# Four graph layers on one core: sorted edges folded in the middle into two chains, one 128x512 scan a tile, and a new order of gathers and scatters in the last layer

## What was changed

The list of edges is folded in the middle. Edges 0 to 12499 lie on partitions 0 to 63 in order, edges 24999 down to 12500 on partitions 64 to 127, so each half is a chain of its own that runs over all 25 tiles. One scan of 128x512 takes both a tile's way forward; its start is the last column of the tile before, read where it lies. Only the destination that the fold cuts in two needs both halves: after the last tile `meet` swaps the last columns and combines them. The way back writes in place and reads its start where it lies. The 300 padding edges of each chain stand in the first tile, so that tile, and no longer the last, is short. The two stages with `pass_back` have their VectorE program unrolled. In the last stage all 25 backward scans run first, gathers land in XS, a tile's output is written over its gathered rows, and GpSimd issues seven tiles of gathers, then one tile of gathers and one of scatters in turn.

```diff
-        def seg_scan(dve, T, k, V, F, m, op0, op1):
-            dve.tensor_tensor_scan(F[0:64, :], m[0:64, :], V[0:64, :], car[0:64, :], op0, op1).then_inc(T("scan0"), 1)
-            dve.wait_ge(T("scan0"), k)
-            dve.tensor_copy(car[64:128, :], F[0:64, HW - 1:HW]).then_inc(T("mid_carry"), 1)
-            dve.wait_ge(T("mid_carry"), k)
-            dve.tensor_tensor_scan(F[64:128, :], m[64:128, :], V[64:128, :], car[64:128, :], op0, op1).then_inc(T("scan1"), 1)
-            dve.wait_ge(T("scan1"), k)
-            dve.tensor_copy(car[0:64, :], F[64:128, HW - 1:HW]).then_inc(T("next_carry"), 1)
-            dve.wait_ge(T("next_carry"), k)
+        def meet(dve, S, F, flag, op0, op1, done):
+            for lo in (0, 64):
+                dve.tensor_copy(swap[64 - lo:128 - lo, :], F[lo:lo + 64, HW - 1:HW]).then_inc(S("swapped"), 1)
+            dve.wait_ge(S("swapped"), 2)
+            dve.scalar_tensor_tensor(F[:, HW - 1:HW], swap[:, :], flag, F[:, HW - 1:HW], op0, op1).then_inc(done, 1)
+
+        def seg_scan(dve, S, s, par, k, V, m):
+            F, start = W[par][7], car[:, :]
+            if not is_tile(s, 0):
+                older, turn = tile_before(par, k)
+                dve.wait_ge(S(f"summed{older}"), turn)
+                start = W[older][7][:, HW - 1:HW]
+            ins = dve.tensor_tensor_scan(F, m, V, start, A.mult, A.add)
+            if is_tile(s, NS - 1):
+                ins.then_inc(S("chain_end"), 1)
+                dve.wait_ge(S("chain_end"), 1)
+                meet(dve, S, F, crossing, A.mult, A.add, S(f"summed{par}"))
+            else:
+                ins.then_inc(S(f"summed{par}"), 1)
...
+        def pass_back(dve, S):
+            def stage(T, s, par, k):
+                yield 0
+                r, start = (NS - 1) - s, car[:, :]
+                if not is_tile(s, 0):
+                    older, turn = tile_before(par, k)
+                    dve.wait_ge(S(f"back{older}"), turn)
+                    start = XD[:, bass.ds((r + 1) * HW, 1)]
+                x = at(XD, r)[:, ::-1]
+                dve.tensor_tensor_scan(x, at(MORE, r)[:, ::-1], x, start, A.mult, A.add).then_inc(S(f"back{par}"), 1)
+            return stage
...
-                pass_back(dve, S4, lambda stage: nodes_vector(dve, S4, NODES, (2, stage)))
+                zero_carry(dve, S4)
+                nodes_vector(dve, S4, NODES, (2, pass_back(dve, S4)), unrolled=True)
...
-                gather(0)
-                gather(1)
-                for s in range(0, NS - 1, 2):
-                    for par in range(2):
-                        if s + par + 2 < NS:
-                            gather(s + par + 2)
-                    for par in range(2):
-                        scatter(s + par)
-                scatter(NS - 1)
+                ahead = 7
+                for s in range(NS + ahead):
+                    if s < NS:
+                        gather(s)
+                    if s >= ahead:
+                        scatter(s - ahead)
...
-                    downward(T, k, at(XS, r), at(MORE, r), at(XD, r), car, A.mult, A.add, "back")
+                for s in range(NS):
+                    r = (NS - 1) - s
+                    x = at(XD, r)[:, ::-1]
+                    if s:
+                        dve.wait_ge(S6("back"), s)
+                    dve.tensor_tensor_scan(x, at(MORE, r)[:, ::-1], x, XD[:, (r + 1) * HW:(r + 1) * HW + 1] if s else car[:, :],
+                                           A.mult, A.add).then_inc(S6("back"), 1)
...
-                    downward(T, k, MX, NEG, P[4 * par][:, ::-1], top, A.add, A.max, "max")
+                    ins = dve.tensor_tensor_scan(MX, NEG, P[4 * par][:, :], start, A.add, A.max)
```

More of the change, by code:

```diff
@@ L131, in of, with tile_before, is_tile @@
     return lambda name: S(f"{name}{par}")
+def tile_before(par, k):
+    return 1 - par, k - 1 + par
+def is_tile(s, n):
+    return isinstance(s, int) and s == n
 def settle(eng, sem):
@@ L257, in filled, with landed, first_col @@
         def filled(s):
[L259 to L265, removed]
+            return [j for j in range(8) if s * HW + (j // 2 + 1) * 128 > PAD]
+        LACK = 16 * (8 - len(filled(0)))
+        def landed(par, k, passes=1):
+            return (k * 128 - (LACK if par == 0 else 0)) * passes
+        def first_col(s):
+            return PAD if is_tile(s, 0) else 0
         def gather_ends(pool, s):
@@ L541, in norm_dve @@
             dve.wait_ge(T("rstd"), k)
[L543 to L546, removed]
+            if free:
+                dve.wait_ge(T(free), 16 * k)
+            dve.tensor_tensor(rows(W[par][6] if into is None else into), rows(norm_bank(par, far)[:, :]), per_row(small[:, par, 16:24]), A.mult).then_inc(T("emb"), 1)
         def back_dve(dve, T, s, par, k, step=1, bank=None):
@@ L936, in edge @@
                     bank = ends_bank(par, 0), ends_bank(par, 1)
-                    hi, n_cols = (64, LASTC) if isinstance(s, int) and s == NS - 1 else (128, HW)
+                    lo = first_col(s)
                     yield 1
@@ L1089, in _ @@
                 link(dve.tensor_scalar(place, place, 8.0, None, A.mult))
-                for i, n in enumerate((-1022.0, -7.0, 1022.0)):
+                link(dve.tensor_tensor(place, place, upper, A.add))
+                for i, n in enumerate((-1022.0, 1016.0)):
                     link(dve.scalar_tensor_tensor(place, part(i), n, place, A.mult, A.add))
@@ L1290, in build @@
         own_bank = lambda par: P[4 * par + 1]
-        whole = lambda s, last: not (isinstance(s, int) and s == last)
+        tile_of = lambda side, s: (s, (NS - 1) - s)[side]
         with nc.Block() as block:
@@ L1797, in stream @@
+                    if is_tile(s, NS - 1):
+                        ins.then_inc(S6("chain_end"), 1)
+                        dve.wait_ge(S6("chain_end"), 1)
+                        meet(dve, S6, MX, no_crossing, A.add, A.max, T("max"))
+                    else:
+                        ins.then_inc(T("max"), 1)
+                    dve.wait_ge(T("max"), k)
+                    dve.tensor_scalar(MB, MX, b2, None, A.add).then_inc(T("b2"), 1)
                     dve.wait_ge(T("b2"), k)
-                    dve.tensor_scalar(FIN, MX, -FMAX, FMAX, A.max, A.min).then_inc(T("clipped"), 1)
+                    dve.tensor_scalar(FIN, MB, -FMAX, FMAX, A.max, A.min).then_inc(T("clipped"), 1)
@@ L1805, in stream @@
                     dve.wait_ge(T("out3"), k)
[L1806 to L1809 removed]
+                    dve.tensor_tensor(W[par][4], Z0, at(XD, s), A.add).then_inc(T("u"), 1)
+                pipelined(dve, S6, None, stream, lambda T, s, par, k: norm_dve(dve, T, s, par, k, None, at(XS, s)), unrolled=True)
@@ L1811, in _ @@
             @block.tensor
             def _(pe):
-                for par in range(2):
-                    pe.sem_inc(S6(f"slot_free{par}"), 1)
                 def stream(T, s, par, k):
```

294 lines of the change are left out of this document (139 added, 155 removed).

## What the kernel has to compute

```python
# layer 1
src_diff = segment_sum(h_src - h_dst, dst, num_segments=n_nodes)
h_diff = segment_sum(src_diff[src] * gate, dst, num_segments=n_nodes)
out = relu(h_diff @ W_ffn.T + b_ffn)
# layer 2
a = z_src @ blk[0] + z_dst @ blk[K] + ex @ w_e + (terms of the 2nd and 3rd moments of z)
w = softmax of leaky(a) over the edges of one dst
out = segment_sum(w[:, None] * (z_src + ez), dst)
# layer 3: the same with 4 heads, and a loop at every node
# layer 4
h = relu(concat([x_i, x_j - x_i]) @ W1 + b1)
out = segment_max(h @ W2 + b2, dst); 0 where there is none
# between them
x = layernorm(x + layer(x))
```

## The kernel as it stood

| what | value |
|---|---|
| time, median of 3 runs | 2555.21 us (2548.3 to 2556.74) |
| span of the profiled execution | 2554.8 us |
| VectorE (DVE) busy | 1851.8 us, 72% of the span |
| TensorE (PE) busy | 1394.2 us, 55% |
| GpSimd (POOL) busy | 1432.5 us, 56%, 1382 instructions |
| ScalarE (ACT) busy | 793.7 us, 31% |
| DMA | 174.84 MB, 68 GB/s over the span |

### Profiler output for the unedited kernel

How to read it: one execution, slowest core, us unless ns; L and a number is a source line. 1 busy time by engine, 2 the same in 40 slices (tenths; PEclk the granted TensorE clock), 3 DMA queues, 4 the chain that set the end, 5 groups by cost and what they waited for, 6 DMA issues and landing times. The chain is left out here.

```text
span 2554.8 us, 26153 instructions
## 1 busy us (share of the span) xinstructions
PE 1394.2 (55%) x5938; PEld 846.9 (33%) x5938; DVE 1851.8 (72%) x3875; ACT 793.7 (31%) x1636; POOL 1432.5 (56%) x1382
## 2 busy tenths in 40 slices
PE   2433434434667578786577677735888542424232
PEld 1333333332344344433244454411333221212121
DVE  3877777776888868886688699976888675555543
ACT  1222322222655545554122355521232110101010
POOL 6777777744777477772000677720000277777776
PEclk9565555566987889998699799966988775556655
DMA  5433333331222233331011344420000011111010
GB/s 173 123 111 106 106 110 90 110 97 55 74 72 74 65 87 88 95 90 54 20 44 43 101 128 128 126 60 20 27 27 31 26 23 24 24 23 24 22 23 13
DMA packets 120403, 174.84 MB, mean 68 GB/s; under 512 B 36128, under 2 KB 42382, under 8 KB 120340
## 3 DMA queue, kind: packets, MB, share of 16 engines
q1 hardware_dynamic: 74836, 129.98, 15.1%
q0 software_dynamic: 43904, 43.81, 8.7%
q10 hardware_dynamic: 1600, 0.33, 0.1%
HBM read 88.48 MB, written 86.74 MB: 69 GB/s over the span
## 5 line engine op out<-in xcount | busy, mean ns | idle before, releaser
L465 POOL DMA_INDIRECT GA<-table,look_i x588 | 615.9, 1047 | 464.8 <-PEq L1582 202.6
L471 PE MATMUL P<-ident,GA 128*128 128x128 f32 x500 | 104.5, 346 | 407.5 <-DMA GB<-in_x,dst_i 195.2
L270 POOL DMA_INDIRECT GA<-in_x,src_i x196 | 211.5, 1079 | 82.8 <-issue 70.1
L1746 POOL DMA_INDIRECT out_x<-work,seg_i x196 | 204.7, 1044 | 59.8 <-issue 59.8
L1738 POOL DMA_INDIRECT GA<-table,look_i x196 | 200.6, 1023 | 59.8 <-issue 59.4
L270 POOL DMA_INDIRECT GB<-in_x,dst_i x196 | 197.0, 1005 | 59.7 <-issue 59.7
L495 PE MATMUL P<-center,work 128*128 128x128 f32 x600 | 113.1, 347 | 211.8 <-DVE work L1806 175.0
L529 ACT ACTIVATE work<-P 128x512 f32<-128x512 f32 x100 | 59.5, 595 | 530.4 <-PE P L495 429.1
L471 PEld LDWEIGHTS P<-ident,GA 128*128 128x128 f32 x500 | 71.3, 175 | 434.8 <-issue 214.7
L1750 POOL MEMSET GA<- 128x512 f32 x1 | 0.5, 525 | 340.7 <-SPq L1731 340.7
L630 PE MATMUL P<-center,work 128*128 128x128 f32 x880 | 146.8, 318 | 80.1 <-ACT work L673 56.0
(11 more groups left out here) (352 smaller groups left out, 3587.3 us busy)
## 6 DMA issues: line engine op xcount, KB each, us to landing
table<-work SPq DMA_DIRECT2D x175, 256.0 KB, 2.7
XN<-in_x SPq DMA_DIRECT2D x98, 256.0 KB, 2.7
out_x<-work SPq DMA_DIRECT2D x85, 256.0 KB, 2.1
GA<-table,look_i POOLq DMA_INDIRECT x784, 2.4
XN<-in_src_pad SPq DMA_DIRECT2D x13, 512.0 KB
cols<-in_dst_pad SPq DMA_DIRECT2D x50, 128.5 KB, 4.6
table<-XN SPq DMA_DIRECT2D x1, 6400.0 KB
src_wide<-in_src_pad SPq DMA_DIRECT2D x12, 512.0 KB, 5.2
```

Of the source, the lines that this page charges most:

```text
L270: pool.indirect_dma_start(buf[:, s % 2, j * D:(j + 1) * D], None, a["x"], bass.IndirectOffsetOnAxis(ap=look[:, s * 8 + j:s * 8 + j + 1], a ...
L465: pool.indirect_dma_start(GA[:, par, j * D:(j + 1) * D], None, table_k, bass.IndirectOffsetOnAxis(ap=look[:, s * 8 + j:s * 8 + j + 1], axis=0)
L471: ins = pe.transpose(dst[:, q * 128:(q + 1) * 128], src[:, q * 128:(q + 1) * 128], ident[:, :])
L1746: pool.indirect_dma_start(out, bass.IndirectOffsetOnAxis(ap=seg_i[:, r * 8 + j:r * 8 + j + 1], axis=0), W[par][6][:, j * D:(j + 1) * D], N ...
```

## Measured

Faster: a run takes 5.6% less time than it did.

The kernel after takes 2411.85 us (2409.82 to 2412.48) against 2555.97 us before: ratio 0.9436, 95% interval 0.9417 to 0.9454, so 144 us faster, outside the forecast range of 2440 to 2512 us.

What follows compares the result with a forecast made beforehand. GpSimd was taken to bound six of eight scan passes, so most of VectorE's 314 us saved lay off the path; 27 + 20 + 15 + 20 - 3 = 79 us won gave 2476 us, range 2440 to 2512.

Steps and rivals of the forecast that it cites:

- the amount of VectorE work: All 25 tiles and 8 passes: one scan of 1.27 us and two copies of 0.15 us less each, 314 us.
- layer 2's backward pass: Gathering stage: GpSimd, saturated, sets the pace; only the stage's end gains, 4 to 6 us.
- the first stage: Edges of layer 1: its end is VectorE's, and with the short tile first the drain begins earlier, 15 us.
- the backward pass for layer 3, layer 1's messages: Gathering stage: GpSimd sets the pace; only the stage's end gains, 4 to 6 us.
- Layer 3's messages: Message stage without gathers, 10.15 us a tile: TensorE's 9.1 us allows about 0.8 us a tile, 20 us.
- The remark that the pace didn't depend on whether VectorE is at 83 or 94%: Stages with gathers: GpSimd, busy 19 of 25 us, is saturated at its issue pace at either VectorE load.
- Layer 4: Last stage: the same 392 GpSimd instructions in another order; only its head gains, 4 to 6 us.
- The messages of layer 2: Message stage without gathers: about 6.6 us a tile falls to near 5.5, above TensorE's 4.9, 27 us.
- The forecast's way to a slower kernel: TensorE holds both message stages' pace; alternation costs 0.1 us on 392 GpSimd instructions against 15 won: 2580 us, slower 0.03.
- One reading: GpSimd issues an indirect DMA every 1.31 to 1.38 us, 1.04 to 1.08 busy and 0.305 issue.

## Afterwards

### Why the prediction was wrong

The direction and the amount of VectorE work were right: one 128x512 scan takes the 1.27 us of a 64x512 one, and VectorE is busy for 319 us less. The main cause of the 144 us is that work. With a second scan and two copies a tile put back in every stage, and the fold and the new order kept, the kernel took 2550.81 us against 2555.32 before (ratio 0.999, 0.9973 to 1.0007). Stage by stage the match is looser: layer 2's backward pass stayed 17 us shorter than before, while the first stage took 7 us more and the backward pass for layer 3 took 4 us more. What was wrong is how much of the work lay on the path: forecast 79 us, measured 144. Three steps failed.

1. **Layer 3's messages: 54 us won, 20 forecast. This step failed most.** The forecast took TensorE's busy time, 90% of a 10.15 us tile, for work that has to be done: 9.1 us. The same products took 7.53 us a tile after. Before, TensorE had waited for the two scans (up to 1.9 us at a time), its granted clock stood at 0.86 over the steady stretch, and its busy time of 8.70 us a tile (86% of that stretch) held 1.17 us of slower products. With the second scan back in this stage alone it took 273.8 us instead of 217.3: 39.5 us of VectorE work cost 56.5. With the same instructions moved out of the chain between TensorE's products the stage took 244.8 us, so about half of that is load and half place. The clock alone doesn't seem to explain it: two more products a tile in the kernel before raised it to 0.97, and the stage grew by 14.8 us for 30 us of work; a higher clock without added work wasn't tried.

2. **Layer 2's backward pass: 36 us won, 5 forecast.** The forecast held that GpSimd, busy for 19 of 25 us, was saturated at a pace that a lighter VectorE wouldn't change, and gave 4 to 6 us for the stage's end. It was saturated as long as it had gathers to issue: from the first to the last it waited for 3.8 us in all. But the pace wasn't fixed. The mean gather fell from 1.068 to 0.995 us, and the way from the first to the last gather from 272.3 to 253.5 us. The end was mis-sized as well: from the last gather to the end of the stage it took 39.4 us before and 22.7 after. Put back in this stage of the new kernel, a second scan and its copies cost 20 us, the short tile at the end 1.5 to 5, and TensorE's old wait for ScalarE nothing; unrolling the VectorE loop of the old kernel won 3; some 8 to 11 us have no shown cause. The remark that the pace didn't depend on whether VectorE is at 83 or 94% compared two stages, not one stage at two loads.

3. **Layer 4: 17 us won, 5 forecast.** The forecast held the duration of a DMA instruction, 1.04 us, for GpSimd's own. With nothing beside it a gather took 0.95 us and a scatter 0.98; one that began while VectorE ran an instruction with two SBUF inputs ended some 0.75 to 0.85 us after that instruction. The 392 instructions were busy for 388.0 us instead of 405.2. With VectorE's second scans put back they took 399.0, so 11 of the 17 us are the halved work; the rest may be the new place of the backward scans, in one block at the stage's start, which no run tries alone. The new order of gathers and scatters is worth nothing beside before: with the old one and the new scans layer 4 took 533.1 us, because the first outputs now wait for all backward scans (18.8 us); issuing seven tiles of gathers ahead hides that.

4. **What held, and what came out smaller.** The messages of layer 2 won 20 us (27 forecast): VectorE was the fuller engine, and TensorE's pace took over (21.5 of 25 us busy). The first stage won 8.6 us (15 forecast), layer 1's messages 5.9 (5 forecast). The backward pass for layer 3 won 2.6 us, less than its scatter from run to run. Its gathers grew no shorter (1.03 and 1.04 us), though half of the scans went: 18 began beside a scan instead of 48, but 29 beside the addition of the bias row instead of 11.

The forecast's way to a slower kernel had TensorE's products hold their pace and alternation make GpSimd's instructions dearer; neither occurred, scatters took 0.992 us instead of 1.044. One reading was off without consequence: a DMA instruction of 1.04 to 1.08 us and 0.305 us of issue give a pace of 1.35 to 1.38 us, not 1.31 to 1.38.

### What to carry to other kernels

Before taking an engine's busy share for its need, look at whether its instructions run at their shortest: TensorE's at a granted clock below 1.00, and GpSimd's above their minimum in the view of durations, both contain what another engine does to them. An engine that issues without waiting sets the pace only up to its last instruction, so split a stage there: ask what lengthens the instructions ahead of that point, and what the other engines still have to do behind it. Beside GpSimd's indirect DMAs, let a VectorE instruction read one of its operands from PSUM where one lies there anyway. Leaving a product in PSUM for the bias addition that follows it was worth about 20 us here (2390.42 against 2411.85 us); a second edit of the kind, in layer 1 on top of it, won nothing (2397.46 us).

### What the runs showed of the hardware

- A tensor_tensor_scan of 128x512 takes 1.27 to 1.29 us, as one of 64x512 does (1.26 to 1.33).
- A gather by indirect DMA of 128 rows costs GpSimd 0.94 to 0.96 us, a scatter 0.98, and there are 0.30 us between two. A gather begun inside a VectorE scan whose two inputs lie in SBUF took up to 1.94 us. The 128x512 scans of the kernel after kept 1.27 to 1.29 us. Reductions, and products and scans with PSUM as one input, left the gathers and scatters at 0.94 to 0.98 on average.
- Granted 0.86 of the full clock, TensorE was busy for 8.70 us a tile with waits of up to 1.9 us; at 1.00 the same products took 7.53. Two more products a tile in the kernel before went with a clock of 0.97.
- 39.5 us of VectorE work cost 56.5 us in a chain with TensorE and 27.5 us beside it.
